# Sums by source: ScalarE builds the one-hot of every fourth tile, and its node steps stand five tile positions later

**Profile.** How to read it: one execution, slowest core, us unless ns; L and a number is a source line. 1 busy time by engine, 2 the same in 40 slices (tenths; PEclk the granted TensorE clock), 3 DMA queues, 4 the chain that set the end, 5 groups by cost and what they waited for, 6 DMA issues and landing times. The chain is left out here.

```text
span 4471.2 us, 84875 instructions
## 1 busy us (share of the span) xinstructions
PE 3856.6 (86%) x17905; PEld 2771.2 (62%) x17905; DVE 3616.0 (81%) x11293; ACT 1928.3 (43%) x5871; POOL 2873.9 (64%) x3320
## 2 busy tenths in 40 slices
PE   2887779877599999979999999998995888888887
PEld 2766568766255555538888888887993445455544
DVE  9877989832799999978888888886776677777775
ACT  4533334333044444438888888885661111111111
POOL 2777767777133333337777777774777777777775
PEclk9999989998799999989999999999997899999998
DMA  5666666666688888855555555554223344434343
GB/s 183 206 203 208 208 164 215 210 208 204 189 248 255 255 255 252 252 166 155 159 158 158 157 159 158 158 158 116 86 79 109 113 116 117 116 116 116 116 118 96
DMA packets 477816, 750.54 MB, mean 168 GB/s; under 512 B 72268, under 2 KB 355050, under 8 KB 477103
## 3 DMA queue, kind: packets, MB, share of 16 engines
q0 software_dynamic: 135312, 387.89, 28.1%
q1 hardware_dynamic: 342032, 357.48, 27.7%
HBM read 555.77 MB, written 195.73 MB: 168 GB/s over the span
## 5 line engine op out<-in xcount | busy, mean ns | idle before, releaser
L1607 POOL DMA_INDIRECT a_row<-h_rows,a_idx x832 | 794.1, 954 | 267.3 <-issue 207.6
L2214 POOL DMA_INDIRECT r_row<-h_rows,r_idx x832 | 799.0, 960 | 254.0 <-issue 145.9
L787 POOL DMA_INDIRECT src_records<-rec,posT x784 | 760.2, 970 | 310.7 <-issue 161.6
L974 PE MATMUL p_h<-X,hotT 128*128 x3136 | 782.4, 402 | 149.3 <-ACT rec L897 95.8
L974 PEld LDWEIGHTS p_h<-X,hotT 128*128 128x128 f32 x3136 | 607.7, 200 | 259.8 <-issue 178.7
L2255 PE MATMUL r_p_s<-r_row,r_hot 128*128 128x272 f32 x1664 | 563.4, 439 | 187.2 <-DVE r_row L2391 117.7
L1240 PE MATMUL s_sums<-s_rec,s_hot 128*128 128x385 f32 x1664 | 647.6, 516 | 62.3 <-DVE s_hot L1426 59.3
L1690 PE MATMUL a_p_q<-nodes,a_hotT 128*128 x1664 | 571.2, 425 | 52.9 <-issue 47.5
L2255 PEld LDWEIGHTS r_p_s<-r_row,r_hot 128*128 128x128 f32 x1664 | 296.1, 201 | 482.6 <-DVE r_row L2391 296.5
L2399 DVE TENSOR_TENSOR sums<-sums,r_p_s 128x272 f32 x832 | 359.5, 432 | 263.9 <-PE r_p_s L2255 256.3
L897 ACT ACTIVATE rec<-p_h,wgtT 128x256 f32<-128x256 f32 x784 | 359.1, 472 | 430.4 <-PE p_h L974 423.8
(11 more groups left out here) (339 smaller groups left out, 6747.1 us busy)
## 6 DMA issues: line engine op xcount, KB each, us to landing
s_rec<-src_records SPq DMA_DIRECT2D x832, 193.0 KB, 3.4
a_locs<-dloc_rows SPq DMA_DIRECT2D x208, 256.0 KB
rec<-in_edge_attr SPq DMA_DIRECT2D x91, 512.0 KB, 4.6
a_row<-h_rows,a_idx POOLq DMA_INDIRECT x832, 4.0
r_row<-h_rows,r_idx POOLq DMA_INDIRECT x832
src_records<-rec,posT POOLq DMA_INDIRECT x784
xin<-x_rows SPq DMA_DIRECT2D x49, 128.0 KB, 2.8
x_rows<-xv SPq DMA_DIRECT2D x49, 128.0 KB
```

The costliest lines, as they stand in the source:

```text
L787: gp.indirect_dma_start(out=src_records, out_offset=bass.IndirectOffsetOnAxis(ap=posT[:, n:n + 1], axis=0), in_=rec[:, g % NB * GROUP + n ...
L974: last = nc.tensor.matmul(p_h[n % HB], hotT[:, q % HR, b, i * P:(i + 1) * P], rows[:, b, :], start=b == 0, stop=b == 1)
L1607: gp.indirect_dma_start(out=row[:, k, 0:D], out_offset=None, in_=env["h2_rows"], in_offset=bass.IndirectOffsetOnAxis(ap=idx[:, k:k + 1], a ...
L2214: gp.indirect_dma_start(out=row[:, k % R, 0:D], out_offset=None, in_=env["h3_rows"], in_offset=bass.IndirectOffsetOnAxis(ap=idx[:, k:k + 1 ...
```

**Timings so far.**

- median of three runs: 4477.82 us (4475.57 to 4481.68)
- profiled execution: 4473.21 us, span 4471.2 us
- busy over the span: TensorE 86%, VectorE 81%, ScalarE 43%, GpSimd 64%
- 1600 to 1700 us, inside the sums by source: TensorE / VectorE / ScalarE busy: 99.42 / 98.28 / 43.26 us
- the same: granted TensorE clock, share of DMA engines busy: 1.00, 0.86
- L1434, VectorE addition, x832: 453.7 us, 545 ns each
- L1426, VectorE one-hot, x832: 302.0 us, 363 ns each
- L1240, TensorE sums, x1664: 647.6 us, 516 ns each

**Task.**

```python
h = jnp.maximum(_layernorm(x, axis=-1), 0.0)
x = x + _L0_gnn_ref(h, src, dst, edge_weight, L0_gnn_weight, L0_gnn_b)
h = jnp.maximum(_layernorm(x, axis=-1), 0.0)
x = x + _L1_gnn_ref(h, edge_index, edge_attr_128, node_vec1, ...)
# in L0: out = jax.ops.segment_sum(msgs, edge_row, num_segments=N_NODES)   edge_row = src
# in L1: sum3d = jax.ops.segment_sum(edge_proj, src, num_segments=num_nodes)
```

**Patch.** ScalarE makes the one-hot of tiles 3, 7, 11, ... in three dependent activations: the source index minus the block's first node, the square of its distance from iota, and a ReLU of one minus that square. VectorE skips these tiles, and TensorE waits for a semaphore of ScalarE's there. ScalarE's node steps move five positions later in its own program, so that they stand after one-hots of tiles that lie further ahead.

```diff
@@ -1036,6 +1036,7 @@
     R, H = SLOT, UNROLL
     LAG = 4
     BANKS = 4
+    OWN, ACT_LEAD = 4, 5
     SCALE = float(D) ** -0.5
 
     STAGE, DEGREE, TURN, COPY, TIMES_W, ATTR, GATE, Z, X1, SIG, STAT1, AVG1 = 5, 7, 7, 8, 9, 10, 11, 10, 12, 12, 13, 14
@@ -1047,6 +1048,8 @@
     with nc.cleanup_on_exit(), ExitStack() as ctx:
         rec = sb(ctx, "s_rec", [P, R, REC])
         hot = sb(ctx, "s_hot", [P, H, P])
+        related_src = sb(ctx, "s_related", [P, 1])
+        far = sb(ctx, "s_far", [P, P])
         b0 = sb(ctx, "s_b0", [P, D])
         blk = sb(ctx, "s_blk", [1, TILES + 2 * PAD], I32)
         start = sb(ctx, "s_start", [1, TILES], I32)
@@ -1090,7 +1093,7 @@
 
         tables, based, cleared = sem("s_tables"), sem("s_based"), sem("s_cleared")
         rec_in = [sem(f"s_rec_in{k}") for k in range(R)]
-        hot_ready = sem("s_hot_ready")
+        hot_ready, act_hot_ready, related, far_ready = (sem("s_" + n) for n in ("hot_ready", "act_hot_ready", "related", "far_ready"))
         summed, block_added = sem("s_summed"), sem("s_added")
         names = ("loaded", "consts", "ones", "w_turned", "w_copied", "bq_ready", "staged", "vec_in", "indeg_in", "deg_min", "deg_ready",
                  "turned", "copied", "times_w", "edge_sums", "gates_in", "gates_ready", "x1_ready", "edge_terms", "z_added1",
@@ -1232,7 +1235,7 @@
             @block.tensor
             def _(pe):
                 def sum_rows(i, k, opening, g):
-                    pe.wait_ge(hot_ready, i + 1)
+                    pe.wait_ge(*((act_hot_ready, i // OWN + 1) if k % OWN == OWN - 1 else (hot_ready, i - i // OWN + 1)))
                     pe.wait_ge(rec_in[k % R], turn_of(k, g) * 16 + 16)
                     if not opening or k >= BANKS:
                         pe.wait_ge(block_added, i - (BANKS - 1))
@@ -1392,10 +1395,28 @@
                         ac.wait_ge(h2t_stored, q * 16)
                     nc.scalar.activation(turned_h[:], p_t[:, 0:DC, :], ACT.Copy).then_inc(S["h2_copied"], 1)
 
-                once = {17 + 4 * n: [copy_weights(n)] for n in range(2 * DC)}
-                once[17 + 8 * DC] = [copy_product]
-                woven(ac, once=once, nodes=[(COPY_H, copy_h2), (NORM2, norm_x2), (NORM1, norm_x1), (ROOT2, deviate(1)), (ROOT1, deviate(0)), (SIG, gates), (COPY, copy_turned),
-                                            (STAGE, stage)])
+                def hots(i, k, opening, g):
+                    if k % OWN < OWN - 1:
+                        return
+                    if i < OWN:
+                        ac.wait_ge(based, 1)
+                    ac.wait_ge(rec_in[k % R], turn_of(k, g) * 16 + 16)
+                    nc.scalar.activation(related_src[:], pbase[:, bass.ds(i, 1)], ACT.Identity, scale=-1.0,
+                                         bias=rec[:, k % R, SRC:SRC + 1]).then_inc(related, 1)
+                    ac.wait_ge(related, i // OWN + 1)
+                    nc.scalar.activation(far[:], c["iota"][:], ACT.Square, bias=related_src[:], scale=-1.0).then_inc(far_ready, 1)
+                    if not opening or k >= H:
+                        ac.wait_ge(summed, i - H + 1)
+                    ac.wait_ge(far_ready, i // OWN + 1)
+                    nc.scalar.activation(hot[:, k % H, :], far[:], ACT.Relu, bias=c["ones"][:, 0:1], scale=-1.0
+                                         ).then_inc(act_hot_ready, 1)
+
+                once = {17 + ACT_LEAD + 4 * n: [copy_weights(n)] for n in range(2 * DC)}
+                once[17 + ACT_LEAD + 8 * DC] = [copy_product]
+                woven(ac, (0, hots), once=once,
+                      nodes=[(ACT_LEAD + p, step) for p, step in (
+                          (COPY_H, copy_h2), (NORM2, norm_x2), (NORM1, norm_x1), (ROOT2, deviate(1)), (ROOT1, deviate(0)),
+                          (SIG, gates), (COPY, copy_turned), (STAGE, stage))])
 
             @block.vector
             def _(ve):
@@ -1420,6 +1441,8 @@
                             skip_runtime_bounds_check_because=BLOCK_RANGE)
 
                 def hots(i, k, opening, g):
+                    if k % OWN == OWN - 1:
+                        return
                     ve.wait_ge(rec_in[k % R], turn_of(k, g) * 16 + 16)
                     if not opening or k >= H:
                         ve.wait_ge(summed, i - H + 1)
```

**After the run.** New time over old: 0.9962, so close to no change.

The changed kernel took 4460.82 us (median of five runs, 4456.14 to 4463.83) against 4477.82 us before. The ratio is 0.9962, with a 95% interval of 0.9949 to 0.9975. That is 17.0 us less, where 41 us less was forecast; 4460.82 us lies in the stated range of 4418 to 4472 us, with less than half of the forecast gain. The profiled execution took 4463.6 us, with a span of 4461.6 us.

What follows compares the result with a forecast made beforehand. VectorE was taken to bound the stage: 1.1 us saved per block less 0.2 us of new stalls brings 15.37 us to about 14.5 us, 0.85 us less; 49 blocks save 42 us. Predicted 4437 us, range 4418 to 4472.

Steps and rivals of the forecast that it cites:

- what a one-hot costs VectorE: VectorE in this stage: about 0.30 us saved per one-hot before a node step, 0.2 us between neighbouring additions, 1.1 us per block.
- new stalls: Allowance of 0.2 us per block, because TensorE follows closely with about 13.8 us of work against VectorE's 14.3 us.
- VectorE, not TensorE, was the limit: VectorE sets the pace of this stage, busy 98.28 of 100 us, despite the modelled 99% of TensorE.
- The row by which the prediction said so: Profile row in which TensorE's weight load waits 208.9 us for the one-hot that VectorE makes.
- ScalarE had room: ScalarE's one-hots, about 1.2 us each, add 4.8 us per block to 6.6 us, which fits in 14.5 us.
- The copy of the transposed sums: This copy may come later, behind a ScalarE one-hot, and stall TensorE by some tenths of a us.
- The way to a slower end: ScalarE's square forces two more 1.28 us table loads per block: pace about 15.9 us, 4504 us; slower overall had chance 0.08.

**Why the prediction was right in direction and wrong in size.**

**Main cause.** In this stage VectorE adds each tile's 128x385 sums to those of its block; between two additions it makes one-hots and does the dense work of the layers for a block (node steps). It does set the pace of the stage, and taking one-hots off it did make the kernel faster, by 17.0 us. The gain fell short of the forecast 41 us for two reasons. First, a one-hot costs VectorE time only where it makes the distance between two additions longer than 0.77 us; the four that were taken away shortened these distances by 0.68 us per block of 16 tiles, not by the forecast 1.1 us. Where no node step stands beside it a one-hot is free: with four one-hots per block moved to ScalarE at such places alone, the kernel took 4477.23 us, as long as before (ratio 0.9999). Second, the faster stage ran into the store of the node rows: with four buffers instead of two for these rows the changed kernel took 4451.1 us, 9.7 us less, while the same four buffers without the change gave nothing (ratio 1.0001).

**The step that failed: what a one-hot costs VectorE.** The prediction took VectorE's time as a sum of pieces of work. It split the 0.77 us from one addition to the next into 0.47 us for the addition and 0.30 us for the one-hot, and counted 0.30 us saved at three of four positions and 0.2 us at the fourth, 1.1 us per block. But 0.77 us is not a sum of two pieces of work. The program makes each addition wait for the semaphore of the addition before (the signal that it is done): 0.56 us of its own and 0.21 us until the next starts, one-hot or not. (No run took this wait out of the program; that the chain sets the distance rests on the run with the four free one-hots and on the traces.) The prediction did see that neighbouring additions wait for each other, and took the wait as 0.56 us, without the 0.21 us behind it. The saving is therefore what a gap has above 0.77 us, at most about 0.26 us, what a one-hot of the usual length adds beside a node step. The 0.30 us that the prediction read held some 0.04 us of the wait as well (0.47 and 0.26 us make 0.73 us, short of 0.77 us). At positions 3, 7, 11 and 15 of a block's 16 tiles, from which the change took the one-hots, the mean distance fell by 0.03, 0.15, 0.26 and 0.24 us (means of 36 blocks in the middle of the stage): 0.68 us per block, or 33 us in 49 blocks (0.68 x 49), where the prediction's 1.1 us make 54 us. (Its block of 15.37 us was a single one; the mean of 36 is 15.66 us, which does not change the differences.)

At position 3 there is no node step, and the whole 0.2 us that the prediction counted there was missing but for 0.03 us. At position 7 there is one of 0.21 us, and 0.29 us of idle time follow it (12.9 us in 45 waits). The program loads the next eight block numbers into registers at this point, and the one-hot used to cover that; this is argued and was not tested. At position 15 a node step of 0.42 us covers the same load.

The Trainium skill, in "VectorE: DVE Perf Modes", section "The DRAIN you can't avoid", tells of eight copies on VectorE that took the same time with a semaphore after each as with one after the last, and says that "the semaphore costs nothing extra here". It does not say that those copies waited for these semaphores. Where an instruction does, as in this case's trace, there is a cost: 0.21 us of idle time stand between an addition and the next that waits for it (1607.47 to 1608.24 us, 0.56 us of it busy), while an instruction that doesn't wait for the addition starts 0.47 us after it.

**The term that was too small: new stalls.** The prediction allowed 0.2 us per block and looked for them at TensorE and at ScalarE's copy. They came at a place it had not looked at. A block's first node sum (the one that starts its node rows) writes the buffer whose rows were stored two blocks earlier. That store is issued about 3.6 us before the sum (the median over the blocks of the changed kernel; 3.8 us before the change, from the start times in the trace), and its landing takes 3.1 us in the median and 4.3 us at most after the change. So the wait was already there, 1.8 us in 4 waits, and with less work between the two it became 10.2 us in 16 (1250 to 1930 us). Whether the store also landed later than before is not shown. The mean distance at this sum grew by 0.24 us per block, a third of the 0.68 us saved. When ScalarE took four one-hots that all stand beside node steps of 0.3 us or more, 21.3 us went into this wait and the kernel took 4463.21 us, no less than with the change itself; with four buffers as well it took 4446.52 us.

The sum by the traces is then 0.68 us saved, 0.24 us given to the wait for the store and 0.14 us to small losses at other positions, most of them VectorE one-hots that took longer: 0.30 us per block, or 15 us in 49 blocks. The forecast was 1.1 less 0.2, 0.9 us; of the 0.60 us that are missing, 0.42 belong to the price of a one-hot and 0.18 to the stalls. From the first addition of the stage to the last it went from 805.2 to 790.2 us, by their start times.

**What held.** VectorE, not TensorE, was the limit: VectorE's additions waited for TensorE 2.3 us of 680 before the change and 3.3 us after it, although TensorE's modelled busy time was 99%. The row by which the prediction said so overstates the case: part of the 208.9 us for which TensorE's weight load waited for one-hots is time in which TensorE still multiplied, and after the change 54.2 us of such idle time stand with no releaser. ScalarE had room: one one-hot takes 1.21 us (start at 1602.42, end at 1603.63 us), the predicted 1.2 us; its busy time rose from 253.09 to 400.23 us of 600, and TensorE waited 0.2 us in all for its one-hots. The copy of the transposed sums, which the prediction feared would come late, held TensorE 0.6 us in all, as before, and its weight load 0.8 us, as before. The way to a slower end, two more table loads per block, did not come: there are 49 loads for the sigmoid and 49 for the square root, as before. The Trainium skill, in "ScalarE: Activation LUTs", section "Table sets: the hidden batching unit", says that cheap functions such as relu, copy and identity are in every set; it does not list the square among them there, and the trace shows that the square needs no load beside sigmoid and square root either.

**What stays open.** With all four one-hots taken from places beside such node steps, and with four buffers, the kernel took 4446.52 us and not the expected 4427 us. More than half of the difference stands where VectorE's remaining one-hots took longer (0.44 us per block at four positions), and nearly all of the slow ones ended 0.08 to 0.09 us after a GpSimd addition that ran beside them. No run moved those additions, and it was not tested how much faster the stage could get before TensorE holds it.

**What to carry to other kernels.**

Before you price an instruction at the distance between its neighbours, ask whether the neighbours depend on each other: if an in-place addition waits for the addition before it, the work between them can be free up to the length of that chain, as here, and moving it to another engine saves only where the gap is longer than the chain. Choose the places of moved work by that, not at equal spacing. Then look for the waits that are nearly there, above all a buffer that is used again about as long after its store as the store takes to land: a faster stage turned them into real ones here, and a deeper ring gave the time back.

**What the runs showed that was not expected.**

- Two additions on VectorE, of which the second waits for the first, start 0.77 us apart with 0.56 us of work: 0.21 us go by between the end of the first and the start of the second that waits for it.
- Moving a quarter of the one-hots (75 us of VectorE's busy time, 208 at 363 ns) shortened the kernel by nothing, 14, 17, 26 or 31 us, according to their positions and one buffer's depth.
- VectorE's one-hot of 0.34 us took 0.54 us in places while a GpSimd addition of 0.72 us ran. This is so in the kernel before, too: of 576 one-hots in 36 blocks 53 took over 0.45 us, and 51 of these ended 0.08 to 0.09 us after a GpSimd addition that ran beside them.
